# Two grouped attentions: the engine loop over four batches written out, with the next batch's first four projections placed among the last units of the batch before

## What was changed

The loop over batches is written out, so addresses and semaphore counts are constants and nothing is set back. Projections and units get buffers of their own. The first four projections of batch b + 1 stand after the unit steps 32 to 35 of batch b on each engine. The next batch's rows are normalised after unit 16, and transposed ahead of projection 4 rather than 1. The moments of the rows of batch b are taken in steps 5 and 6 of batch b + 1's projections, and directly into their place. Cut to its core:

The constants of the schedule:

```diff
         projections = []
...
+        NP, NM, NT = len(projections), len(norm), len(turns)
+        TURN_AT, LEAD = 4, 4
```

The buffers; before, projections and units shared one room:

```diff
-        shared = sb("shared", [P, max(9 * GW, 4 * KT * P + 4 * GW)])
-        raw = shared[:, 0:3 * GW].rearrange("p (s h d) -> p s h d", s=3, h=REP)
...
+        raw, squares = sb("raw", [P, 3, REP, HD]), sb("squares", [P, 2, REP, HD])
+        unit, turned = sb("unit", [P, 2, REP, HD]), sb("turned", [P, 2, REP, HD]) if rope else None
+        probs, probsT = sb("probs", [P, 2, KT * P]), sb("probsT", [P, 2, KT, P])
+        heads, headsT = sb("heads", [P, 2, REP, HD]), sb("headsT", [P, 2, REP, P])
```

VectorE:

```diff
-            with nc.vector.Fori(0, B) as b:
-                chain[0] = 0
-                for j in range(TB):
-                    nc.vector.tensor_scalar(
-                        xn[:, j, :], resid[:, bass.ds(b * TB + j, 1), :], mv[:, bass.ds(b * TB + j, 1), 0],
-                        rstd[:, bass.ds(b * TB + j, 1)], ALU.subtract, ALU.mult).then_inc(xn_ready, 1)
...
-                dve.wait_ge(dve_chain, chain[0])
-                dve.sem_inc(dve_chain, -chain[0])
-                end_turn(dve, turn_passed, turn_go["dve"])
+            def project_step(b, i):
+                if biased and i < NP:
+                    take_projection(b, i)
+                if i - 2 in norm:
+                    normalise(b, norm[i - 2])
+                if i - 1 in norm:
+                    variance(b, norm[i - 1])
+                if b and i in (LEAD + 1, LEAD + 2):
+                    dve.wait_ge(y_added, b * NG)
+                    take_moments(dve, (b - 1) * TB + i - LEAD - 1)
...
+            def unit_step(b, u):
+                if u < U:
+                    maximum(b, u)
+                if 1 <= u <= U:
+                    take_probsT(b, u - 1)
+                if u >= 5 and (u - 5) % REP == 0 and (u - 5) // REP < NG:
+                    normalise_heads(b, (u - 5) // REP)
+                if u >= 7 and (u - 7) % REP == 0:
+                    add_output(b, (u - 7) // REP)
+
+            normalise_rows(0)
+            for b in range(B):
+                for i in range(LEAD if b else 0, NP + 2):
+                    project_step(b, i)
+                for u in range(U):
+                    unit_step(b, u)
+                    if u == U // 2 and b + 1 < B:
+                        normalise_rows(b + 1)
+                for u in range(U, U + LEAD):
+                    unit_step(b, u)
+                    if b + 1 < B:
+                        project_step(b + 1, u - U)
+            dve.wait_ge(y_added, B * NG)
+            for j in range(TB):
+                take_moments(dve, (B - 1) * TB + j)
```

ScalarE (its loop changes like TensorE's):

```diff
+            def project_step(b, i):
+                if i == TURN_AT + 1:
+                    act.wait_ge(xnT_psum, b + 1)
+                    nc.scalar.copy(xnT[:], ps_m[:].rearrange("p (c q) -> p c q", c=C)).then_inc(xnT_ready, 1)
+                if not biased and i < NP:
+                    take_projection(b, i)
+                if i in norm:
+                    square(b, norm[i])
+                if i - 1 in norm:
+                    rsqrt(b, norm[i - 1])
+                if i - 3 in norm:
+                    take_unitT(b, norm[i - 3])
```

TensorE:

```diff
-            def project(i):
+            def project(b, i):
                 kind, a, g = projections[i]
                 if i >= 4:
-                    pe.wait_ge(proj_taken, i - 3)
+                    pe.wait_ge(proj_taken, b * NP + i - 3)
+                elif b:
+                    if i == 0:
+                        pe.wait_ge(ctx_loaded, 16 * b)
+                    pe.wait_ge(probs_ready if rope else max_ready, b * U - 1 + i // 2)
...
+            def transpose_rows(b):
+                pe.wait_ge(xn_ready, TB * (b + 1))
+                if b:
+                    pe.wait_ge(y_added, b * NG)
...
+            def project_step(b, i):
+                if i == TURN_AT:
+                    transpose_rows(b)
+                if i < NP:
+                    project(b, i)
+                if i > NP:
+                    scores(b, i - NP - 1)
+                if i - 3 in norm:
+                    transpose_unit(b, norm[i - 3])
...
+            for b in range(B):
+                for i in range(LEAD if b else 0, NP + 3):
+                    project_step(b, i)
+                for u in range(U):
+                    unit_step(b, u)
+                for u in range(U, U + LEAD):
+                    unit_step(b, u)
+                    if b + 1 < B:
+                        project_step(b + 1, u - U)
```

SyncE:

```diff
-            with nc.sync.Fori(0, B) as b:
-
-                sp.wait_ge(proj_ready, 2 * KM)
-                sp.dma_start(ctxT[:], w["ctxT1"][:, :, bass.ds(b + 1, 1), :]).then_inc(ctx_loaded, 16)
-                reset_turn(sp, per_turn, turn_passed, turn_go)
+            for b in range(1, B):
+                sp.wait_ge(proj_ready, (b - 1) * NP + 2 * KM)
+                sp.dma_start(ctxT[:], w["ctxT1"][:, :, b, :]).then_inc(ctx_loaded, 16)
```

More of the change, by code:

```diff
@@ L483, in take_projection, with variance, normalise @@
                 ins.then_inc(proj_taken, 1)
[L485 to L487 removed]
+            def variance(b, m):
+                dve.wait_ge(squares_ready, b * NM + m + 1)
+                n = link(nc.vector.tensor_reduce(ss[:, m, :], squares[:, (b * NM + m) % 2], AX_X, ALU.add))
                 dve.wait_ge(dve_chain, n)
                 nc.vector.tensor_scalar(ss[:, m, :], ss[:, m, :], 1.0 / HD, eps, ALU.mult, ALU.add).then_inc(var_ready, 1)
[L491 removed]
+            def normalise(b, m):
                 kind, a, g = projections[at_norm[m]]
[L493 to L495 removed]
+                x = b * NM + m
+                value = raw[:, x % 3]
+                if x >= 2:
+                    dve.wait_ge(unitT_psum, x - 1)
                 if m in turns:
[L497 to L498 removed]
+                    n = b * NT + turns.index(m)
+                    straight = unit[:, x % 2]
                     j = a - KM if kind == "k" else a
@@ L510, in normalise, with maximum @@
                     value = straight
[L511 to L515, removed]
+                dve.wait_ge(rs_ready, x + 1)
+                nc.vector.tensor_tensor(unit[:, x % 2], value,
+                                        rs[:, m, :].unsqueeze(2).broadcast_to([P, REP, HD]), ALU.mult).then_inc(unit_ready, 1)
+            def project_step(b, i):
[8 more added lines that the diff above has]
+                    take_moments(dve, (b - 1) * TB + i - LEAD - 1)
+            def maximum(b, u):
                 g, j, h = tile(u)
-                dve.wait_ge(scores_ready, u + 1)
+                x = b * U + u
+                dve.wait_ge(scores_ready, x + 1)
                 if rope:
                     if u == 0:
-                        dve.wait_ge(rs_ready, NM)
+                        dve.wait_ge(rs_ready, (b + 1) * NM)
                     c = link(nc.vector.tensor_reduce(negmax[:, u:u + 1], ps_s[:, u % 2, 0:keys(j)], AX_X, ALU.max, negate=True))
@@ L544, in normalise_heads @@
                 dve.wait_ge(dve_chain, c)
-                if n >= 2:
-                    dve.wait_ge(headsT_psum, n - 1)
+                if b * NG + n >= 2:
+                    dve.wait_ge(headsT_psum, b * NG + n - 1)
                 nc.vector.tensor_tensor(heads[:, n % 2], ps_o[:],
-                                                    rinv[:, a:b].unsqueeze(2).broadcast_to([P, REP, HD]), ALU.mult).then_inc(heads_ready, 1)
-            with nc.vector.Fori(0, B) as b:
-                chain[0] = 0
-                for j in range(TB):
-                    nc.vector.tensor_scalar(
-                        xn[:, j, :], resid[:, bass.ds(b * TB + j, 1), :], mv[:, bass.ds(b * TB + j, 1), 0],
-                        rstd[:, bass.ds(b * TB + j, 1)], ALU.subtract, ALU.mult).then_inc(xn_ready, 1)
[L556 to L586, removed]
-                dve.wait_ge(dve_chain, chain[0])
-                dve.sem_inc(dve_chain, -chain[0])
-                end_turn(dve, turn_passed, turn_go["dve"])
@@ new lines, in normalise_heads, with add_output @@
+                                        rinv[:, lo:hi].unsqueeze(2).broadcast_to([P, REP, HD]), ALU.mult).then_inc(heads_ready, 1)
+            def add_output(b, n):
+                dve.wait_ge(y_ready, b * NG + n + 1)
+                if n >= TB:
+                    dve.wait_ge(y_added, b * NG + n - TB + 1)
+                row = resid[:, b * TB + n % TB, :]
+                nc.vector.tensor_tensor(row, ps_m[:, 0:D], row, ALU.add).then_inc(y_added, 1)
+            def unit_step(b, u):
[7 more added lines that the diff above has]
+                    add_output(b, (u - 7) // REP)
@@ L594, in _ @@
                 pool.wait_ge(setup, 4 * TB + 2)
-            with nc.gpsimd.Fori(0, B) as b:
-                for m in range(NM):
+            for b in range(B):
+                for n, m in enumerate(turns):
                     i = at_norm[m]
                     kind, a, g = projections[i]
[L599 to L611, removed]
```

(136 more changed lines are left out.)

121 lines of the change are left out of this document (57 added, 64 removed).

## The computation

```python
    def _L1_xattn_ref(x, h_ctx_kv, wq, wk, wv, wo, wk_ctx, wv_ctx, q_norm_w, k_norm_w):
        ...
        q = (x @ wq).reshape(B, L, NUM_HEADS, HEAD_DIM)
        k = (x @ wk).reshape(B, L, NUM_KV_HEADS, HEAD_DIM)
        v = (x @ wv).reshape(B, L, NUM_KV_HEADS, HEAD_DIM)
        q = rms_norm(q, q_norm_w)
        k = rms_norm(k, k_norm_w)
        k_ctx = (h_ctx_kv @ wk_ctx).reshape(B, T, NUM_KV_HEADS, HEAD_DIM)
        v_ctx = (h_ctx_kv @ wv_ctx).reshape(B, T, NUM_KV_HEADS, HEAD_DIM)
        k_ctx = rms_norm(k_ctx, k_norm_w)
        ...
        q = q * cos + rotate_half(q) * sin
        k = k * cos + rotate_half(k) * sin
        k_full = jnp.concatenate([k_ctx, k], axis=1)
        ...
        scores = jnp.einsum('blhd,bmhd->bhlm', q, k_full) * scale + mask
        probs = jax.nn.softmax(scores, axis=-1)
        out = jnp.einsum('bhlm,bmhd->blhd', probs, v_full)
        out = out.reshape(B, L, NUM_HEADS * HEAD_DIM)
        return out @ wo
    ...
    x = x + _L0_xattn_ref(_layernorm(x, axis=-1), ...)
    x = x + _L0_ffn_ref(_layernorm(x, axis=-1), ...)
    x = x + _L1_xattn_ref(_layernorm(x, axis=-1), ctx_2048, ...)
    x = x + _L1_ffn_ref(_layernorm(x, axis=-1), ...)
    x = x + _L2_xattn_ref(_layernorm(x, axis=-1), ctx_2048, ...)
    x = x + _L2_ffn_ref(_layernorm(x, axis=-1), ...)
    x = x + _L3_xattn_ref(_layernorm(x, axis=-1), ctx_2048, mask_1xSxS2_ff0, ...)
    x = x + _L3_ffn_ref(_layernorm(x, axis=-1), ...)
```

## The kernel as it stood

| | |
|---|---|
| median of 3 runs | 2107.38 us (2107.01 to 2107.59) |
| the profiled execution's own time | 2110.24 us |
| its span | 2108.5 us |
| TensorE matmul busy | 1843.8 us (87%) |
| VectorE busy | 1233.1 us (58%) |
| ScalarE busy | 828.4 us (39%) |
| GpSimd busy | 235.7 us (11%) |
| mean granted TensorE clock | 0.954 |

### Its profile

One profiled execution on the slowest core, in us unless ns is written; L12 is line 12 of the kernel. 1 busy time (PEld: TensorE's weight loads), 2 busy tenths in 40 slices (PEclk: granted clock), 3 DMA queues, 4 the chain that ended last, 5 costly groups with the idle time before them and its releaser, 6 DMA issues. The chain is left out here.

```text
span 2108.5 us, 30129 instructions
## 1 busy us (share of the span) xinstructions
PE 1843.8 (87%) x10644; PEld 1284.0 (61%) x10644; DVE 1233.1 (58%) x2706; ACT 828.4 (39%) x1739; POOL 235.7 (11%) x270
## 2 busy tenths in 40 slices
PE   5899999989989998995678874589899899898999
PEld 3566647856865884783345552457657567476776
DVE  4443466547647654655767776876475565654443
ACT  2222263335326325333666664543243243432222
POOL 1111130002003002002100002700000000000221
PEclk9999999999999999997899996899999999998999
DMA  5300010000000000002010003020000000000000
GB/s 233 141 1 1 1 72 1 1 11 1 1 2 10 1 1 11 1 1 90 32 40 12 2 2 150 1 117 1 1 10 0 10 0 0 10 0 0 1 1 20
DMA packets 12498, 52.12 MB, mean 25 GB/s; under 512 B 1888, under 2 KB 3168, under 8 KB 9824
## 3 DMA queue, kind: packets, MB, share of 16 engines
q1 hardware_dynamic: 12384, 50.54, 6.3%
HBM read 49.49 MB, written 1.05 MB: 24 GB/s over the span
## 5 line engine op out<-in xcount | busy, mean ns | idle before, releaser
L676 ACT ACTIVATE l1x_shared<-l1x_ps_s,l1x_small 128x640 f32<-128x640 f32 (+1 forms) x128 | 120.0, 938 | 282.2 <-DVE l1x_small L523 282.2
L521 DVE TENSOR_REDUCE l1x_small<-l1x_ps_s 128x1 f32<-128x640 f32 (+1 forms) x128 | 114.0, 891 | 113.0 <-PE l1x_ps_s L733 113.0
L754 PE MATMUL l1x_ps_o<-l1x_v,l1x_shared 128*128 128x128 f32 x1408 | 178.5, 275 | 1.6 <-DVE l1x_shared L538 1.6
L676 ACT ACTIVATE l3x_shared<-l3x_masked,l3x_small 128x512 f32<-128x512 f32 x128 | 92.4, 722 | 200.9 <-DVE l3x_small L528 200.9
L754 PEld LDWEIGHTS l1x_ps_o<-l1x_v,l1x_shared 128*128 128x128 f32 x1408 | 167.3, 192 | 2.3 <-DVE l1x_shared L538 2.3
L754 PE MATMUL l3x_ps_o<-l3x_v,l3x_shared 128*128 128x128 f32 x1024 | 137.1, 277 | 3.2 <-DVE l3x_shared L538 3.2
L528 DVE CUSTOM_DVE_ANT_0 l3x_masked<-l3x_ps_s,weights 128x512 f32<-128x512 f32 x128 | 88.2, 691 | 83.5 <-PE l3x_ps_s L730 83.5
L730 PE MATMUL l1x_ps_s<-l1x_kT,l1x_qT 128*128 128x512 f32 x256 | 133.3, 603 | 0.0
L730 PE MATMUL l3x_ps_s<-l3x_kT,l3x_qT 128*128 128x512 f32 x256 | 132.6, 600 | 0.0
L754 PEld LDWEIGHTS l3x_ps_o<-l3x_v,l3x_shared 128*128 128x128 f32 x1024 | 125.2, 193 | 3.9 <-DVE l3x_shared L538 3.9
L1112 PE MATMUL l0f_ps_u<-weights,l0f_xnT 128*128 128x512 f32 (+1 forms) x320 | 126.4, 538 | 0.0
(11 more groups left out here) (410 smaller groups left out, 3680.1 us busy)
## 6 DMA issues: line engine op xcount, KB each, us to landing
weights<-in_ctxT SPq DMA_DIRECT2D x12, 512.0 KB, 4.1
weights<-in_l0f_d SPq DMA_DIRECT2D x1, 2176.0 KB, 22.9
weights<-in_l0f_g SPq DMA_DIRECT2D x1, 2112.0 KB, 15.6
weights<-in_l0f_u SPq DMA_DIRECT2D x1, 2112.0 KB, 19.9
l0x_ctxT<-in_ctxT SPq DMA_DIRECT2D x4, 512.0 KB, 9.7
l0x_ctx<-in_ctx SPq DMA_DIRECT2D x4, 512.0 KB, 10.4
weights<-in_l1x_wq SPq DMA_DIRECT2D x1, 2048.0 KB, 11.2
weights<-in_l1x_wo SPq DMA_DIRECT2D x1, 2048.0 KB, 15.6
```

What stands on the lines that cost most here:

```text
L521: c = link(nc.vector.tensor_reduce(negmax[:, u:u + 1], ps_s[:, u % 2, 0:keys(j)], AX_X, ALU.max, negate=True))
L676: nc.scalar.activation(probs[:, u % 2, 0:keys(j)], src, ACT.Exp, bias=negmax[:, u:u + 1], scale=query_rs(u) if rope else -1.0, accum_out=r ...
L754: last = nc.tensor.matmul(ps_o[:, h, :], probsT[:, u % 2, k, :], v[:, k, g * HD:(g + 1) * HD], start=(k == 0), stop=(k == n - 1))
```

## Measured

Faster: a run takes 3.6% less time than it did.

The changed kernel took 2032.82 us (median of 4 runs, 2029.59 to 2034.99) where the kernel before took 2107.49 us: the ratio is 0.9642, with a 95% interval of 0.9623 to 0.966, a gain of 75 us. It lies in the range of the prediction, near its lower end, 13 us under the 2046 us forecast.

The account below looks back on a forecast made before the run. TensorE was taken to bound both attentions, idling between batches. Boundaries gave 3 x (11.7 + 7.2) = 57 us, last loop ends about 2 us per stage, perhaps offset by normalisation: about 60 us saved, 2046 us, range 2030 to 2062.

Parts of the forecast that it names:

- TensorE sets the pace and idles only between batches: Both grouped attentions: TensorE bounds them, with gaps between batches of 7.13 us (causal) and 3.98 us (context).
- a boundary is worth 11.7 us in the causal and 7.2 us in the context attention: Unit 30's values to first transposition of keys: saves 11.7 us of 25.2 (causal), 7.2 us of 20.4 (context).
- the work left: TensorE's work remaining at one boundary if projections cover every wait: 13.5 us causal, 12.6 us context.
- the 0.6 us I added for VectorE's and ScalarE's share: Context boundary: about 0.6 us, as VectorE takes projections and ScalarE's copy of the heads waits behind a normalisation.
- one boundary stands for three: One boundary priced per attention and multiplied by three: 3 x (11.7 + 7.2) = 57 us.
- the last turn's end is worth 2 us in each stage: The last batch's loop end in each attention: about 2 us more saved, estimated from idle stretches.
- the row normalisation among the units gives about as much back: Row normalisation put into unit 16: may lose about as much as the last loop ends' 2 us per stage.
- unrolling might starve the engines of instructions: Four-times-longer program stalls engines: half a microsecond in 256 units costs 128 us, ending near 2175 us; slower overall 0.04.
- the slow rows: Causal attention's first projection after the gap: four matmuls take 3.78 us, where eight later take 3.60 us.

## Afterwards

### Why the prediction was right, and 13 us short

**The main cause of the gain is the end of the loop's turn, not the early projections.** With the loop written out and the early projections taken away the kernel still kept a ratio of 0.9701 (0.9685 to 0.9717) to the kernel before; with them it is 0.9642 (0.9623 to 0.966). So of 75 us some 12 us are the placement; the other 63 us are the turn's end, some 50 us, and the order of the rows and moments, 13 us. They split, when the parts are put back one after another, by the differences of the ratios times 2110 us: a meeting of all engines, 4 us; SyncE's 25 or 26 semaphore additions with its waits for the counters, 19 us; the old order of the rows and moments, 13 us; the jump, with the last turn's end and the registers in the addresses, 27 us. The traces of single executions say much the same: from the weighted values of the last unit but one to the next batch's first transposition of keys, the six boundaries take 139.1 us before and 69.6 us after, and the steps are 13 us (placement), 8, 18, 13 and 18 us, the last all in the causal attention; 5 us more of the jump's step lie in the two last turns' ends. Each figure holds what the clock did in those executions, part of it ahead of the gap and in single boundaries only, and they belong to this order of steps. The prediction priced the boundary as one sum and did not say which part would be worth most.

**That TensorE sets the pace and idles only between batches: right in the main.** In the kernel before it stood still for 7.1 us at a boundary of the causal attention and 4.0 us in the context attention; after it no idle time is listed at the former and 0.38 us at the latter. It also waits some 4 us in each batch where the units begin, before and after the change, which the prediction leaves out and the change doesn't touch.

**That a boundary is worth 11.7 us in the causal and 7.2 us in the context attention: right in kind, too small.** Over all three, from the first score to the last, it is 13.1 and 9.6 us each, which makes 3 x (1.4 + 2.4) = 11 us of the 13. The term that was mis-sized is the work left. I summed the listed durations of TensorE's groups (13.5 and 12.6 us), but each group's listed end overlaps the next one's start: a projection listed with 1.88 us is followed after 1.72 us, values listed with 1.50 us after 1.34. From start to start, the same chain took 11.72 and 11.48 us, with 0.44 us for the rows behind it, which makes 1.3 to 1.4 us a boundary. Of the 0.6 us I added for VectorE's and ScalarE's share in the context attention 0.38 us appeared, as TensorE's wait for ScalarE's copy of the heads. The other 1.1 us of the context attention's 2.4 fit the clock, as the next paragraph shows.

**That one boundary stands for three: not quite.** In the context attention the second boundary was the one I read, at 20.4 us. At the third, 21.7 us long, the output product ran at half clock in the kernel before (3.55 instead of 2.00 us). The granted clock also dips among the units themselves. In windows from the first score to the values of unit 30, batches 1 to 3 of the kernel before (columns: us, busy of PE, PEld, DVE, ACT, POOL, then the granted clock):

```profile
1423.70:1511.90 88.20, 85.25 (x527) 65.89 (x526) 51.94 (x122) 33.19 (x79) 0.00 (x0) 1.00 0.00 1
1558.40:1648.10 89.70, 86.97 (x527) 67.02 (x526) 52.07 (x122) 33.21 (x79) 0.00 (x0) 0.98 0.00 0
1694.70:1784.30 89.60, 86.87 (x526) 66.91 (x525) 51.98 (x122) 33.20 (x79) 0.00 (x0) 0.98 0.00 0
```

Two of three lost 1.4 to 1.5 us at a clock of 0.98; after the change only the first did (89.4, 87.8 and 87.8 us). So these dips come and go and are not tied to the boundary's length alone.

**That the last turn's end is worth 2 us in each stage and the row normalisation among the units gives about as much back: both off, together 5 us.** The ends were worth 2.9 and 3.9 us. In the context attention two of the three unit stretches with the normalisation in them take 87.8 us, as long as the last batch's without it: nothing is given back. (The two traces differ by 79.9 us, 5 us more than the medians, so these parts add up to more than 13.)

**That unrolling might starve the engines of instructions: it did the opposite.** Jumping back cost the fetch. In the causal attention TensorE restarted 3.0 us after VectorE, with two 16 KB instruction packets around the jump; when its turn was cut from 1850 matmuls and weight loads to some 1500 by leaving out half of the weighted values, the lag was gone, the gap fell from 7.1 to 4.1 us, and after the first turn no instruction packet passed. The context attention's turn, 1320 of them, never showed the lag. The Trainium skill, "Runtime: NRT & Kernel Launch", section "Instruction fetch mechanics", says that a taken branch whose target isn't in the current window of two pages has to wait for a DMA to fetch the target page, and gives the instruction memory as 2048 instructions for TensorE. The trace agrees that a jump can wait for a fetch, 3.0 us in the long turn, but not with a window of two pages, 512 instructions by that section: turns of 1320 and some 1500 jumped back without a packet. It doesn't show 2048 as the limit either: for the long turn it records some 1920 instructions of TensorE, its semaphore instructions counted.

**The clock is a part of the turn's price that I counted only through the slow rows.** After the gap the first projection's matmuls ran at half speed, 3.78 us for four where eight take 3.60 us, the lower of the two levels, 1.2 instead of 2.4 GHz. The kernel before around its second causal boundary, ahead of the gap and behind it (columns as above; the clock stands third from the end):

```profile
605.00:617.00 12.00, 9.42 (x63) 7.96 (x62) 4.92 (x12) 1.67 (x3) 0.00 (x0) 1.00 0.00 0
624.00:630.00 6.00, 6.00 (x11) 2.73 (x11) 0.86 (x2) 1.69 (x3) 0.00 (x0) 0.55 0.02 5
```

Filling the wait with matmuls that nobody reads brought those four down to 1.98 us in the context attention and the whole kernel to a ratio of 0.9949, 11 us, with the loop left as it was. The Trainium skill, "TensorE: Matmul & The Clock Gate", section "Loop structure matters more than you think", says that the loop nest decides whether matmuls run warm, and has as its bad case a long wait, there for a DMA, that leaves the engine cold. The trace agrees, here for a wait at the loop's end: 3.00 against 1.98 us for the same four matmuls.

### What to carry to other kernels

Before moving work into the waits ahead of a loop's end, look at the end itself: here its jump, resets and meeting were worth some four times what the better placement of work was (50 against 12 us). Compare when each engine restarts after the jump; here the one that came 3.0 us late while instruction packets passed had a loop body too long to jump back to without a fetch. To price work packed behind other work on TensorE, go from start to start in the timeline rather than adding the listed durations, and read all the boundaries.

### What had not been expected of the hardware

- A meeting of five engines over semaphores idled TensorE for only 0.33 us; 25 or 26 additions on SyncE and its waits for the counters brought that to 2.5 us.
- The clock can fall before a long gap: in the written-out kernel with the old order the output product took 3.01 to 3.17 us instead of 2.00 at all three boundaries of the context attention, after three waits of 0.46, 1.00 and 0.67 us. Without the first of these waits (no early projections, no meeting) the same product took 2.00, 2.00 and 3.32 us, and with a meeting added behind it 3.17, 3.12 and 3.42 us. So the waits alone don't decide it, and each fall costs 1 to 1.5 us; when it comes and when not stays open.
- In the written-out kernel with the old order the context attention's gap was shorter than in the kernel before (2.9 instead of 4.0 us) and its boundaries took no less (62.6 against 62.5 us for three), for this reason.
